# Reordering the first attention and two projections of a fused transformer block

### Which function is being tuned?

```python
x = x + L0_xattn(layernorm(x), ctx, mask0, ...)  # 16 heads of 16 channels, 77 context positions
x = x + L0_ffn(layernorm(x), ...)                # one 256x256 product of values rounded to fp8
x = x + L1_xattn(layernorm(x), ctx, ctx, mask1, ...)
x = x + L1_ffn(layernorm(x), ...)                # 8 experts, the 2 likeliest of each position

# L0_xattn: two attentions and an FFN, each followed by a residual norm
ca = mha(x, ctx, mask, cq, ck, cv)               # attention 0: keys and values from the context
x = self_output(ca, x, co, g1, be1)              # norm 1
sa = mha(x, x, None, sq, sk, sv)                 # attention 1: self-attention
x = self_output(sa, x, so, g2, be2)              # norm 2
x = self_output(gelu(x @ fi + fi_b), x, fo, g3, be3)
# mha: softmax(q k' / 4 + mask) v for each head
# self_output(h, r): layernorm(h @ w + b + r) * g + be
```

### What was edited?

In attention 0 one half of the queries (qs 1) goes behind the first maxima phase, the values of stream 0 go ahead of the maxima, and the maxima, their turns and the exponentials of the first half of the heads are interleaved. The first two groups of maxima are turned one at a time; only the first is copied by ScalarE. Behind norms 1 and 2, the first block of channels counts as ready by itself (`feat_half`, and `feat_rounded` counted for each block), and the keys' projection of attention 1 and the first FFN phase go through block 0 for all tiles ahead of block 1. Some filler counts are smaller.

```diff
-    stack = {0: [("q", a), ("ctx",), ("k", a), ("qs", a, 0), ("ks", a, 0), ("qs", a, 1)],
+    stack = {0: [("q", a), ("ctx",), ("k", a), ("qs", a, 0), ("ks", a, 0)],
...
     if a == 0:
-        scores = maxima(0) + split(0) + maxima(1) + split(1) + maxima(2) + split(2) + values[0] + maxima(3) + split(3) + values[1] + mt(1)
-        scores += ex(0, 0, 1) + copied + mt(3) + ex(1, 0, 1) + pv(0, 0, 1)
+        scores = values[0] + maxima(0) + split(0) + [("qs", a, 1)] + maxima(1) + split(1) + mt(0) + maxima(2) + split(2) + ex(0, 0) + mt(1)
+        scores += maxima(3) + split(3) + ex(0, 1) + values[1] + copied + mt(3) + ex(1, 0, 1) + pv(0, 0, 1)
...
 def on_scalar(a, g):
-    return g < (2, 3, 1)[a]
+    return g < (1, 3, 1)[a]
 def turned_with(a, g):
-    return (g - 1, g) if a == 0 else (g,)
+    return (g - 1, g) if (a, g) == (0, 3) else (g,)
...
 KEEP_UP = {
-    ('mx', 0, 0): (0, 1), ('k', 1): (8, 0), ('ffn1', 0): (7, 0),
+    ('k', 1): (5, 0), ('ffn1', 0): (4, 0),
...
-    ins.then_inc(c.counted("feat_rounded" if k == KC - 1 else "act_step", s), 1)
+    ins.then_inc(c.counted("feat_rounded", s), 1)
...
-    ins.then_inc(c.counted("act_read" if k == KC - 1 else "act_step", s), 1)
+    ins.then_inc(c.counted("act_read" if k == KC - 1 else "feat_half", s), 1)
...
+                elif ph == ("k", 1):
+                    weights_of("sk")
+                    for k in range(KC):
+                        for t in STREAMS:
+                            if k == 0:
+                                if c.news("feat_half", t, 1):
+                                    eng.wait_ge(sems["feat_half"][t], 1)
+                            elif c.unread(t, ("z_t", 1)):
+                                eng.wait_ge(*c.reader(t, ("z_t", 1)))
+                        for s in STREAMS:
+                            last = mm(free(s, ph)[:, 0:S], W("sk", k, s * P, (s + 1) * P), feat[:, k, :], start=k == 0, stop=k == KC - 1)
+                            if k == KC - 1:
+                                fill(last, s, ph)
...
                     if ph[1] == 0:
-                        for s in STREAMS:
-                            rounded_part(s)
+                        for k in range(KC):
+                            for t in STREAMS:
+                                if c.news("feat_rounded", t, k + 1):
+                                    eng.wait_ge(sems["feat_rounded"][t], k + 1)
+                            for s in STREAMS:
+                                rounded_part(s, k)
```

More of the change, by code:

```diff
@@ L254 @@
 KEEP_UP = {
-    ('z_t', 0): (24, 0), ('q', 0): (4, 0), ('mx', 0, 0): (0, 1), ('mt', 0, 3): (1, 0),
+    ('z_t', 0): (24, 0), ('q', 0): (4, 0), ('mt', 0, 3): (1, 0),
     ('ot', 0, 1): (0, 0),
-    ('ao_t', 0): (1, 0), ('z_t', 1): (13, 0), ('k', 1): (8, 0),
[1 row of a table removed]
+    ('ao_t', 0): (1, 0), ('z_t', 1): (13, 0), ('k', 1): (5, 0),
[1 row of a table added]
     ('k', 2): (1, 0), ('x_add',): (6, 8), ('z_fp8',): (1, 0), ('ffn8',): (8, 0), ('z_t', 5): (17, 0), ('q', 2): (5, 0),
@@ L265 @@
            "var_ready", "z_ready", "resid_ready", "x_biased", "pv_done", "o_full", "o_read_0", "o_read_1",
-           "fp16_ready", "feat_rounded", "feat_split", "gelu_split", "x_copied", "logits_ready", "expl_ready", "weights_ready",
+           "fp16_ready", "feat_half", "feat_rounded", "feat_split", "gelu_split", "x_copied", "logits_ready", "expl_ready", "weights_ready",
            "stack_ready", "wt_full", "wt_copied", "bias_full", "bias_read", "x_summed")
@@ L872, in _ @@
                                                   col[:, E_SO + k:E_SO + k + 1], ALU.mult, ALU.add)
-                            ins.then_inc(c.counted("feat_rounded" if k == KC - 1 else "dve_step", s), 1)
+                            ins.then_inc(c.counted("feat_rounded", s), 1)
                     if n in (1, 2):
@@ L878, in _ @@
                                                   col[:, e_ + k:e_ + k + 1], ALU.mult, ALU.add)
-                            ins.then_inc(c.counted("dve_read" if k == KC - 1 else "dve_step", s), 1)
+                            ins.then_inc(c.counted("dve_read" if k == KC - 1 else "feat_half", s), 1)
                     else:
@@ L1422, in _, with rounded_part @@
                     eng.wait_ge(ffn_lo_ready, SPLITS_FI)
-                    for s in STREAMS:
-                        if c.news("feat_rounded", s, 1):
-                            eng.wait_ge(sems["feat_rounded"][s], 1)
-                    def rounded_part(s):
+                    def rounded_part(s, k):
                         b = free(s, ph)
@@ L1429, in rounded_part @@
                             f = FB // 2 * s + 2 * ph[1] + m
-                            for k in range(KC):
-                                for i, part in enumerate(weight_parts("fi", k, f * P, (f + 1) * P)):
-                                    mm(b[:, m * S:(m + 1) * S], part, feat_hi[:, k, :], start=m == k == i == 0, stop=True, skip_group_check=True)
+                            for i, part in enumerate(weight_parts("fi", k, f * P, (f + 1) * P)):
+                                mm(b[:, m * S:(m + 1) * S], part, feat_hi[:, k, :], start=m == k == i == 0, stop=True, skip_group_check=True)
                     if ph[1] == 0:
-                        for s in STREAMS:
-                            rounded_part(s)
+                        for k in range(KC):
[4 more added lines that the diff above has]
+                                rounded_part(s, k)
                     for s in STREAMS:
```

### What does the profiler show before the change?

How to read it: one execution, slowest core, us unless ns; L and a number is a source line. 1 busy time by engine, 2 the same in 40 slices (tenths; PEclk the granted TensorE clock), 3 DMA queues, 4 the chain that set the end, 5 groups by cost and what they waited for, 6 DMA issues and landing times.

```text
span 132.8 us, 2620 instructions; the slowest of 8 cores (132.0 to 132.8 us)
## 1 busy us (share of the span) xinstructions
PE 123.2 (93%) x979; PEld 101.6 (76%) x979; DVE 82.4 (62%) x251; ACT 60.7 (46%) x136; POOL 50.6 (38%) x93
## 2 busy tenths in 40 slices
PE   6987999989999999998999998899999998999990
PEld 6877997468897876657899997799776667887680
DVE  2426384356356997373666999753384485679882
ACT  4324518759367179665237706465604651140100
POOL 8600438005999551000570002625012799640000
PEclk9999999999999999999999999999999999999999
DMA  3989999830000008900000000000000000000002
GB/s 101 171 226 355 332 360 291 296 127 0 0 0 0 7 0 299 332 9 0 0 0 5 0 0 0 0 5 0 2 0 0 5 0 0 0 0 0 5 0 79
DMA packets 3920, 9.98 MB, mean 75 GB/s; under 512 B 1247, under 2 KB 2244, under 8 KB 3268
## 3 DMA queue, kind: packets, MB, share of 16 engines
q1 hardware_dynamic: 3764, 9.80, 23.1%
q10 hardware_dynamic: 144, 0.02, 0.1%
HBM read 9.55 MB, written 0.26 MB: 74 GB/s over the span
## 4 chain that ended last, share of the span: by engine, by line
PE 54%; DVE 22%; POOL 11%; ACT 4%; issue 4%; DMA 3%; DVEq 0%; POOLq 0%
POOL w_lo L575 8%; PE ring L1187 7%; PE ring L1177 5%; PE ring L1294 5%; PE ring L1289 4%; PE obank L1198 4%; PE ring L1321 3%; DVE Z L862 3%; DMA X<-in_x 3%; PE obank L1187 3%; PE ring L1363 2%; PE ring L1223 2%; PE obank L1418 2%; PE ring L1355 2%; PE ring L1324 2%
## 5 line engine op out<-in xcount | busy, mean ns | idle before, releaser
L1177 PE MATMUL ring<-busy 128*128 128x256 f32 x137 | 24.0, 322 | 1.8 <-POOL busy L511 1.1
L1177 PEld LDWEIGHTS ring<-busy 128*128 128x128 f32 x137 | 20.2, 214 | 2.7 <-POOL busy L511 1.1
L721 ACT ACTIVATE probs<-ring 77x512 f32<-77x512 f32 (+1 forms) x32 | 17.1, 605 | 6.0 <-PE ring L1363 5.8
L948 DVE TENSOR_REDUCE mxv<-ring 128x2 f32<-128x512 f32 x16 | 9.8, 685 | 2.1 <-PE ring L1324 2.1
L538 POOL TENSOR_TENSOR rstd<-mv,half_neg 128x1 f32<-128x1 f32 x6 | 3.3, 554 | 19.0 <-DVE mv L839 19.0
L667 ACT ACTIVATE q_hi<-ring,col 128x256 fp32r<-128x256 f32 (+1 forms) x12 | 5.1, 424 | 11.7 <-PE ring L1187 11.4
L575 POOL TENSOR_TENSOR w_lo<-w,w_hi 128x512 fp32r<-128x512 f32 x8 | 10.1, 1298 | 0.0
L921 DVE SCALAR_TENSOR_TENSOR q_lo<-ring,col,q_hi 128x256 fp32r<-128x256 f32 (+1 forms) x12 | 4.9, 419 | 7.9 <-ACT q_hi L667 7.7
L540 POOL TENSOR_TENSOR rstd<-mv,half_neg 128x2 f32<-128x2 f32 x4 | 2.8, 701 | 17.3 <-DVE mv L846 17.3
L1289 PE MATMUL ring<-q_hi,sel 128*128 128x256 f32 (+1 forms) x48 | 9.4, 292 | 0.0
L556 POOL CAST mpad<-mxv 128x8 fp32r<-128x8 f32 x12 | 2.4, 202 | 17.8 <-DVE mxv L946 12.5
(11 more groups left out here) (215 smaller groups left out, 292.6 us busy)
## 6 DMA issues: line engine op xcount, KB each, us to landing
w<-in_weights SPq DMA_DIRECT2D x4, 1024.0 KB, 12.4
w<-in_weights SPq DMA_DIRECT2D x6, 256.0 KB, 9.2
w<-in_weights SPq DMA_DIRECT2D x2, 768.0 KB, 12.1
row<-in_rows SPq DMA_DIRECT2D x1, 1408.0 KB, 10.8
X<-in_x SPq DMA_DIRECT2D x1, 256.0 KB, 3.6
w_raw<-in_w_t SPq DMA_DIRECT2D x1, 256.0 KB
out<-X SPq DMA_DIRECT2D x2, 128.0 KB, 1.7
ctx_raw<-in_ctx SPq DMA_DIRECT2D x1, 77.0 KB
```

Of the source, the lines that this page charges most:

```text
L721: a_.activation(probs[s][0:np_, 2 * (gb % 2) + row_half(s, ph[3]), :], b[0:np_, :], ACT.Exp, scale=QSCALE).then_inc(c.counted("act_read", ...
L948: ins = v.tensor_reduce(mxv[:, gr, :, p, ph[2] // 2 % 2], b[:, :].rearrange("p (t k) -> p t k", t=TT), AX.X, ALU.max)
L1177: mm(b[:, 0:2 * P], busy[:, 0:P], busy[:, :], start=True, stop=True)
```

### How fast was the old version?

| what | value |
| --- | --- |
| time, median of 3 runs (lowest, highest) | 135.17 us (134.68, 137.37) |
| time of the profiled execution | 134.59 us |
| its span, first to last instruction, slowest core | 132.8 us |
| TensorE matmul (PE) busy | 123.2 us, 93% |
| VectorE (DVE) busy | 82.4 us, 62% |
| ScalarE (ACT) busy | 60.7 us, 46% |
| GpSimd (POOL) busy | 50.6 us, 38% |
| chain that ended last | PE 54%, DVE 22%, POOL 11%, ACT 4% |

### What happened to the run time?

Change in run time: +0.58%.

| | before | after |
| --- | --- | --- |
| time, median of 12 runs each (lowest, highest) | 134.70 us (134.51, 137.87) | 138.40 us (135.35, 151.06) |
| ratio after to before, 95% interval | | 1.0058 (1.0036 to 1.0079) |
| time of the profiled execution | 134.59 us | 142.44 us |
| its span, slowest core | 132.8 us | 140.6 us |
| median span of the cores at full clock | 132.6 us | 133.3 us |

The change made the kernel slower by 0.6%, some 0.8 us; the median is higher still because in 8 of the 12 executions at least one core had TensorE at half clock for so long that its mean granted clock was 0.963 or less, and the ratio leaves those executions out. The last line of the table takes every core of every execution whose mean granted clock was at least 0.994 (after: 69 of 96 cores; before: 237 of 248, from the 31 runs beside the first four experiments).

What follows compares the result with a forecast made beforehand. The prediction took the kernel as one dependent chain, mostly TensorE. Its terms, -0.37 and -0.36 behind the norms and +0.2 in the first attention, gave about -0.5 us from a typical 135: 134.5 us, range 133.5 to 135.6.

Steps and rivals of the forecast that it cites:

- the term for the first attention: First attention: the last exponential, whose end sets the rest, comes 0 to 0.4 us later, entered as +0.2 us.
- The two norms: Behind norms one and two: TensorE starts on VectorE's first block, without waiting for the second; -0.37 and -0.36 us.
- 1.4 by the forecast: First attention: the new order starts the first pair of exponentials about 1.4 us earlier.
- the values' copy ahead of the last maxima's copy on VectorE: First attention: values' copy (0.47 us) now just ahead of last maxima's copy (0.76 us); before, two microseconds earlier.
- Downstream nothing swallows the gain: After the changed stretches: GpSimd's 10.09 us of weight splits move with the chain, so the gain is kept.
- The other side that the prediction named: First attention: interleaved maxima wait for each copy and split in turn, losing 1.5 us or more; time about 136.0 us.

Runs made afterwards that it cites:

- the first four experiments: Norms' part alone (ratio 0.9954); on the changed kernel: two idle stretches filled (1.0103), the same plus three VectorE writes (1.0076), last turn not awaiting last maxima (1.0019).
- the two with 251: The kernel before (134.70 us) and that kernel with only the norms' block order added (ratio 0.9954).
- all five with 252: The change (ratio 1.0058) and it with seven fillers (1.0103), last turn freed (1.0019), eleven fillers (1.0075), or many fillers (full-clock cores 136.0 us).

### Why was the prediction wrong?

The prediction was 134.5 us, 0.5 us faster than a typical 135. Measured was a ratio of 1.0058 (1.0036 to 1.0079), some 0.8 us slower, and a median of 138.4 us, outside the range of 133.5 to 135.6. The step that failed is the term for the first attention: +0.2 us in the sum, +1.00 us measured. A second loss of 0.37 us, in the third attention, was put at nothing. These two make the kernel slower; that the median left the range is the work of fallen clocks, as cores that kept full clock (a mean granted clock of at least 0.994) ended 0.7 us later than before, which by itself would give about 135.4 us (my estimate, 134.7 + 0.7), inside the range.

**The two norms: right.** The forecast was that the keys' projection and the first FFN phase start 0.37 and 0.36 us earlier, as VectorE's first block is ready that much ahead of its second. They start 0.32 and 0.31 us earlier (the start written out for the first, 33.84 instead of 34.24 us, is 0.40 us and doesn't match the 0.37 of the sum), and with this part of the change alone, the old first attention put back, the kernel took 0.9954 times the time before (0.9914 to 0.9994).

**The first attention: the main cause, and a mis-sized term.** The forecast was a loss of 0 to 0.4 us. On a core at full clock the first exponential starts 1.14 us earlier (1.4 by the forecast), but the last one ends 1.00 us later. The forecast saw that the last two pairs of exponentials need maxima that now come after a first pass, but blamed the values' copy ahead of the last maxima's copy on VectorE. That copy ends at 22.32 us, before the turn's result is there at 22.98. What holds the end is one dependent line without other work in it: last maxima on VectorE, split on GpSimd, turn (TensorE transposes the split maxima), copy, scores. In the order before, the second pair of turns had its maxima ready while TensorE was still busy with the first exponentials' scores; in the new order the last maxima come behind a turn and a full set of scores, and TensorE runs out of work: its load for the last turn stands idle for 0.56 us. With the last turn freed from the last maxima (it took the third group twice instead, so its result is of no use), the last exponential ended 0.60 us earlier and the full-clock cores at 132.8 instead of 133.3 us. The other 0.4 us of the 1.00 is open in part. The trace has TensorE waiting 0.26 us for the keys' copy, as the first maxima now follow with only half of the values between, and the load for the second single turn idle for 0.27 us; what these cost was not tested by itself.

**"Downstream nothing swallows the gain": wrong.** GpSimd's weight splits did move with the chain, 0.68 us later. But VectorE lost 0.37 us in the third attention, at an instruction that the change doesn't touch, and TensorE waited for it. The instruction is the second of two that write the rest part of the queries; from the first to it is 1.23 us, against 0.86 us before. With three tiny writes added early to VectorE's stream the interval went back to 0.86 us, and the full-clock cores from 133.3 to 133.0 us. The change moved a turn's copy to VectorE and made its stream one instruction longer (252 against 251 in the pages). The kernels with 251 or 255 VectorE instructions have 0.85 to 0.87 us, all five with 252 have 1.22 to 1.24 us, and the one with 255 has the new order of the first attention too. So the loss depends on the place of the instruction in the stream and not on the data. The Trainium skill, page "Runtime: NRT & Kernel Launch", section "Instruction fetch mechanics", says that each engine refills its instruction memory in blocks and that crossing a block's border is mostly hidden. Here 0.37 us were not hidden, if it is such a border. The traces fit: they hold an 8 KB transfer of kind "instruction" on queue 14 that starts 0.63 to 0.97 us after the delayed instruction on every core of the five kernels with the delay, 1.04 to 1.33 us after it in the two with 251, and 5.5 to 5.8 us ahead of it with the three writes added, so it moves with VectorE's stream. That crossing the border is what made VectorE wait is inferred from this and was not shown by itself.

The sum for the cores at full clock: +1.00 in the first attention, -0.32 and -0.31 behind the norms, +0.37 in the third attention, +0.74 us; the full-clock cores differ by 133.3 - 132.6 = 0.7 us.

**The clock: not foreseen.** It makes the median what it is. Of 96 cores in twelve executions of the changed kernel, 24 had a mean granted clock between 0.95 and 0.994, against 2 of 248 before, and the worst core sets the time. With the old first attention and the new norms it was 0 of 80, so the new first attention with its filler counts brings it. With eleven more fillers put into TensorE's pauses there, long and short, it was 1 of 96, and the median time was 136.4 us instead of 138.4; with only the two longest pauses filled it was 16 of 80. So what TensorE does in the interleaved stretch brings it, the short pauses included. Whether it is the pauses as such or too little work in the whole stretch is not separated, as a filler changes both. Nor are the fillers a remedy: on the cores at full clock the eleven cost 0.4 us, and falls under 0.95 were still there (8 of 96 cores, 3 of 96 without them).

**The other side that the prediction named** was that the interleaved maxima wait for each copy and split in turn, at a cost of 1.5 us or more. That is what happened, at 1.00 us instead of 1.5, and it belonged in the sum: the sum in effect treated TensorE as busy through the whole stretch, although the new order puts each turn right behind the maxima it needs.

### What carries over to other kernels?

The two parts of the change should have been judged apart: the projections behind the norms gained 0.6 us by themselves, and the new first attention, with what came of it, lost 1.3 us (133.3 against 132.0 us on the cores at full clock). An earlier first result is worth nothing if the last one sets the end: follow the last item through every engine of the new order, here maxima, split, turn, copy and scores, and look for what the in-order engine does meanwhile. Short pauses on TensorE can cost twice, once as time and again when the granted clock falls on some core, so after a reordering look at the new pauses, and at the spans of all cores rather than one. When a loss appears in untouched code, shift the engine's stream by a few harmless instructions before looking for a reason in the data.

### What did the runs show of the hardware?

**Idle tenths of a microsecond, and half the clock on some cores.** The windows view of the profiled execution of the changed kernel on core 2 (window, its length, busy time of PE, PEld, DVE, ACT and POOL, granted clock, DMA share, GB/s):

```profile
15.50:16.00 0.50, 0.24 (x4) 0.10 (x2) 0.00 (x0) 0.37 (x2) 0.00 (x0) 1.00 0.82 336
...
20.50:21.00 0.50, 0.50 (x12) 0.50 (x12) 0.36 (x2) 0.40 (x1) 0.24 (x2) 0.92 1.06 328
21.00:21.50 0.50, 0.50 (x8) 0.27 (x4) 0.50 (x2) 0.00 (x0) 0.00 (x0) 0.50 0.93 311
...
31.00:31.50 0.50, 0.50 (x5) 0.50 (x4) 0.01 (x1) 0.00 (x0) 0.00 (x0) 0.84 0.00 0
31.50:32.00 0.50, 0.50 (x5) 0.40 (x3) 0.49 (x4) 0.00 (x0) 0.00 (x0) 1.00 0.00 0
```

The granted clock falls from 2.4 to 1.2 GHz near 20.9 us, after a stretch of small products with pauses (0.24 us of work in the half microsecond from 15.5), and comes back near 31.2 us; this core ends at 137.0 us. On core 6 it fell near 16.4 us, right behind the same pause (0.24 us of work), and came back near 36.9 us; this core ends at 140.6 us. Core 5 had the same pause in the same execution (0.24 us of work from 15.5 to 16.0) and stayed at full clock, ending at 133.3 us. With the same program and pauses, then, some cores fall and others don't. The Trainium skill, page "TensorE: Matmul & The Clock Gate", Part 1, says that a monitor of how busy the array has been gates the clock between half and full rate. The rows agree with the two levels.

**The position of an instruction.** One VectorE instruction started 0.37 us later behind its data than before, on all eight cores, and three writes 80 us ahead of it took that away; an 8 KB instruction transfer moved with the stream, from 0.63 to 0.97 us behind that instruction to 5.5 to 5.8 us ahead of it. That the engine waited for such a refill is inferred, not shown. The unexpected part is that it can land on the critical chain of code that was left alone.
